# Coupling network of a two-layer macaron block: own PSUM banks for layers 2 and 3, another order on three engines, coupling row a step later

## The diff under test

From step 3 on, each of the four blocks of layer 2 and each of the two blocks of layer 3 has a bank of its own; the four banks of U and V, free by then, serve for it (`f0_bank`). The first block of layer 2 waits for h1 two blocks at a time, not for all eight. From step 3 on PE runs layer 3 of the step before behind two blocks of layer 2 instead of one, and ACT interleaves h1, h2 and h3 in another order. DVE computes the row of step i - 2, not i - 1, in step i, between the second and the third of the four parts of the mix; the rows 9 and 10 come directly before the final pass of groups 0 and 1.

```diff
--- before.py
+++ after.py
@@ -464,16 +464,31 @@
             i = T.matmul(v, w, xn[:, (c + 4) % 8, :], start=(c == 0), stop=(c == 7))
         i.then_inc(*s["f0uv"].up(call, t, m))
 
+    def f0_bank(self, i, name, m):
+
+        if i < 3:
+            return self.pb[4 + m % 2] if name == "h2" else self.pb[6]
+        if name == "h2":
+            return self.pb[4 + m] if m < 2 else self.pbig[:, (m - 2) * 512:(m - 1) * 512]
+        return self.pbig[:, 1024:1536] if m else self.pb[6]
+
     def pe_f0_h2(self, call, i, m):
         s, T, sb = self.s, self.T, self.sb
-        ps = self.pb[4 + m % 2]
-        if m == 0:
-            T.wait_ge(s["f0h1"].sem, s["f0h1"].at(call, i, 7))
-            if i == 0:
-                T.wait_ge(s["f0w_cn2"].sem, s["f0w_cn2"].at(call))
-        if i or m >= 2:
-            T.wait_ge(s["f0h2"].sem, s["f0h2"].at(*((call, i, m - 2) if m >= 2 else (call, i - 1, 2 + m))))
+        ps = self.f0_bank(i, "h2", m)
+        if i == 0 and m == 0:
+            T.wait_ge(s["f0w_cn2"].sem, s["f0w_cn2"].at(call))
+        if i < 3 and m >= 2:
+            T.wait_ge(s["f0h2"].sem, s["f0h2"].at(call, i, m - 2))
+        elif i > 3:
+            T.wait_ge(s["f0h2"].sem, s["f0h2"].at(call, i - 1, m))
+        elif i and m < 2:
+            T.wait_ge(s["f0h2"].sem, s["f0h2"].at(call, i - 1, 2 + m))
+        elif i == 3:
+            T.wait_ge(s["f0u"].sem, s["f0u"].at(call, 3, 7))
+            T.wait_ge(s["f0v"].sem, s["f0v"].at(call, 3, 7))
         for c in range(NCH):
+            if m == 0 and c % 2 == 0:
+                T.wait_ge(s["f0h1"].sem, s["f0h1"].at(call, i, c + 1))
             j = T.matmul(ps, sb["cn2"][:, c, m * 128:(m + 1) * 128], sb[f"f0h1b{i % 2}"][:, c, :], start=(c == 0), stop=(c == 7))
         j.then_inc(*s["f0h2mm"].up(call, i, m))
 
@@ -484,10 +499,14 @@
             T.wait_ge(s["f0w_cn3"].sem, s["f0w_cn3"].at(call))
             T.wait_ge(s["lx_var"].sem, s["lx_var"].at(call, 3))
         for m in range(2):
-            if i or m:
+            if i > 3:
+                T.wait_ge(s["f0h3"].sem, s["f0h3"].at(call, i - 1, m))
+            elif i == 3 and m:
+                T.wait_ge(s["f0v"].sem, s["f0v"].at(call, 3, 7))
+            elif i or m:
                 T.wait_ge(s["f0h3"].sem, s["f0h3"].at(*((call, i, 0) if m else (call, i - 1, 1))))
             for c in range(4):
-                j = T.matmul(self.pb[6], sb["cn3"][:, c, m * 128:(m + 1) * 128], sb[f"f0h2b{i % 2}"][:, c, :], start=(c == 0), stop=(c == 3))
+                j = T.matmul(self.f0_bank(i, "h3", m), sb["cn3"][:, c, m * 128:(m + 1) * 128], sb[f"f0h2b{i % 2}"][:, c, :], start=(c == 0), stop=(c == 3))
             j.then_inc(*s["f0h3mm"].up(call, i, m))
 
     def pe_f0_z(self, call, i):
@@ -542,9 +561,11 @@
                     if i == 2 and m in (0, 1):
                         self.pe_f0_gc(call, 2 + m)
             self.pe_f0_h2(call, i, 0)
-            if i:
+            if 0 < i < 3:
                 self.pe_f0_h3(call, i - 1)
             self.pe_f0_h2(call, i, 1)
+            if i >= 3:
+                self.pe_f0_h3(call, i - 1)
             self.pe_f0_h2(call, i, 2)
             if i:
                 self.pe_f0_z(call, i - 1)
@@ -593,17 +614,17 @@
         if m == 0 and i >= 2:
             S.wait_ge(s["f0h3mm"].sem, s["f0h3mm"].at(call, i - 2, 1))
         S.wait_ge(s["f0h2mm"].sem, s["f0h2mm"].at(call, i, m))
-        S.activation(sb[f"f0h2b{i % 2}"][:, m, :], self.pb[4 + m % 2], AF.Gelu, bias=sb["bias_cn2"][:, m:m + 1]).then_inc(*s["f0h2"].up(call, i, m))
-
-    def act_f0_h3(self, call, i):
+        S.activation(sb[f"f0h2b{i % 2}"][:, m, :], self.f0_bank(i, "h2", m), AF.Gelu, bias=sb["bias_cn2"][:, m:m + 1]).then_inc(*s["f0h2"].up(call, i, m))
+
+    def act_f0_h3(self, call, i, m):
         s, S, sb = self.s, self.S, self.sb
-        if i:
-            S.wait_ge(s["f0zmm"].sem, s["f0zmm"].at(call, i - 1))
-        else:
-            S.wait_ge(s["lx_n"].sem, s["lx_n"].at(call, 3, 3))
-        for m in range(2):
-            S.wait_ge(s["f0h3mm"].sem, s["f0h3mm"].at(call, i, m))
-            S.activation(sb["f0h3b"][:, m, :], self.pb[6], AF.Gelu, bias=sb["bias_cn3"][:, m:m + 1]).then_inc(*s["f0h3"].up(call, i, m))
+        if m == 0:
+            if i:
+                S.wait_ge(s["f0zmm"].sem, s["f0zmm"].at(call, i - 1))
+            else:
+                S.wait_ge(s["lx_n"].sem, s["lx_n"].at(call, 3, 3))
+        S.wait_ge(s["f0h3mm"].sem, s["f0h3mm"].at(call, i, m))
+        S.activation(sb["f0h3b"][:, m, :], self.f0_bank(i, "h3", m), AF.Gelu, bias=sb["bias_cn3"][:, m:m + 1]).then_inc(*s["f0h3"].up(call, i, m))
 
     def act_f0_th(self, call, i):
         s, S, sb = self.s, self.S, self.sb
@@ -639,41 +660,51 @@
                 self.act_f0_xsq(call, 1)
             if m == 4:
                 self.act_f0_xinv(call, 1)
-        for i in range(12):
-            if i < 3:
-                for m in range(4):
-                    if i == 2 and m in (0, 1, 2):
-                        self.act_f0_gc(call, m + 1)
-                    self.act_f0_uv(call, i + 1, m)
-                    if m == 0 and i < 2:
-                        self.act_f0_xsq(call, i + 2)
-            elif i < 11:
+        for i in range(3):
+            for m in range(4):
+                if i == 2 and m in (0, 1, 2):
+                    self.act_f0_gc(call, m + 1)
+                self.act_f0_uv(call, i + 1, m)
+                if m == 0 and i < 2:
+                    self.act_f0_xsq(call, i + 2)
+            self.act_f0_h2(call, i, 0)
+            if i < 2:
+                self.act_f0_xinv(call, i + 2)
+            if i:
+                self.act_f0_h3(call, i - 1, 0)
+                self.act_f0_h3(call, i - 1, 1)
+            self.act_f0_h2(call, i, 1)
+            self.act_f0_h2(call, i, 2)
+            if i:
+                self.act_f0_th(call, i - 1)
+            self.act_f0_h2(call, i, 3)
+            for m in range(4, NCH):
+                self.act_f0_uv(call, i + 1, m)
+        for i in range(3, 12):
+            more = i < 11
+            if more:
                 self.act_f0_h1(call, i + 1, 0)
                 self.act_f0_h1(call, i + 1, 1)
             self.act_f0_h2(call, i, 0)
-            if i < 2:
-                self.act_f0_xinv(call, i + 2)
-            if 3 <= i < 11:
+            if more:
                 self.act_f0_h1(call, i + 1, 2)
                 self.act_f0_h1(call, i + 1, 3)
-            if i:
-                self.act_f0_h3(call, i - 1)
             self.act_f0_h2(call, i, 1)
-            if 3 <= i < 11:
+            if more:
                 self.act_f0_h1(call, i + 1, 4)
+            self.act_f0_h3(call, i - 1, 0)
+            if more:
+                self.act_f0_h1(call, i + 1, 5)
+            self.act_f0_h3(call, i - 1, 1)
+            if more:
+                self.act_f0_h1(call, i + 1, 6)
             self.act_f0_h2(call, i, 2)
-            if 3 <= i < 11:
-                self.act_f0_h1(call, i + 1, 5)
-            if i:
-                self.act_f0_th(call, i - 1)
+            if more:
+                self.act_f0_h1(call, i + 1, 7)
+            self.act_f0_th(call, i - 1)
             self.act_f0_h2(call, i, 3)
-            if 3 <= i < 11:
-                self.act_f0_h1(call, i + 1, 6)
-                self.act_f0_h1(call, i + 1, 7)
-            if i < 3:
-                for m in range(4, NCH):
-                    self.act_f0_uv(call, i + 1, m)
-        self.act_f0_h3(call, 11)
+        self.act_f0_h3(call, 11, 0)
+        self.act_f0_h3(call, 11, 1)
         self.act_f0_th(call, 11)
 
 
@@ -757,34 +788,38 @@
             V.tensor_tensor(al, al, sb["tmpb"], ALU.subtract).then_inc(*r.up(call, i, 3))
             V.tensor_tensor(be, be, c, ALU.add).then_inc(*s["f0row"].up(call, i))
 
-    def dve_f0_mix(self, call, i):
+    def dve_f0_mix_start(self, call, i):
         s, V, sb = self.s, self.V, self.sb
         cyc, t = i // 4, i % 4
-        U, W, b = sb[f"f0U{t}"], sb[f"f0V{t}"], s["f0b"]
+        b = s["f0b"]
         V.wait_ge(s["f0row"].sem, s["f0row"].at(call, i - 4))
         if s["f0pre"].n:
             V.wait_ge(s["f0pre"].sem, s["f0pre"].n)
         if cyc == 2:
             V.tensor_copy(sb["f0a"], sb["f0al"][:, t, :]).then_inc(*b.up(call, i, "a"))
         V.tensor_copy(sb["f0b"], sb["f0be"][:, t, :]).then_inc(*b.up(call, i, "b"))
-        a2 = sb["f0a"].unsqueeze(1).to_broadcast([128, 2, GRP])
-        b2 = sb["f0b"].unsqueeze(1).to_broadcast([128, 2, GRP])
         V.wait_ge(b.sem, b.n)
         V.wait_ge(s["f0v"].sem, s["f0v"].at(call, t, 7))
         V.wait_ge(s["f0u"].sem, s["f0u"].at(call, t, 7))
-        for k in range(4):
-            pre, tmp = sb[f"f0pre{k % 2}"], sb["f0tmp"]
-            ks = slice(2 * k, 2 * k + 2)
-            if i > 4 or k >= 2:
-                V.wait_ge(s["f0h1"].sem, s["f0h1"].at(*((call, i, 2 * k - 3) if k >= 2 else (call, i - 1, 2 * k + 5))))
-            V.tensor_tensor(pre, W[:, ks, :], b2, ALU.mult).then_inc(*b.up(call, i, k, 0))
```

(82 more changed lines are left out.)

## The computation

```python
def _coupling_net(h, w1, b1, w2, b2, w3, b3, w4, b4):   # 1024 -> 1024 -> 512 -> 256 -> 1
    h = _gelu(h @ w1 + b1)
    h = _gelu(h @ w2 + b2)
    h = _gelu(h @ w3 + b3)
    return jax.nn.sigmoid(h @ w4 + b4)
...
    out = x
    for _ in range(NUM_CYCLES):                         # 3
        tf = _coupling_net(out, ...)
        combined = 0.7 * gf + 0.3 * tf
        coupling = BASE_COUPLING + adaptive_range * (combined - 0.5) * 2.0
        out = out + coupling * _twist(out)
...
x = x + 0.5 * _L0_ffn_ref(_layernorm(x), ...)           # call "a"
x = x + _L0_attn_ref(_layernorm(x), ...)
x = x + 0.5 * _L0_ffn_ref(_layernorm(x), ...)           # call "b"
# layer 1: feed-forward, attention, feed-forward (not touched)
```

## Baseline

| what | before |
|---|---|
| median of 3 runs | 3301.39 us (3296.49 to 3584.93) |
| the profiled execution | 3298.96 us |
| its span, slowest of 8 cores | 3297.4 us (3264.3 to 3297.4) |
| PE busy | 2420.4 us, 73% |
| DVE busy | 1568.5 us, 48% |
| ACT busy | 1301.7 us, 39% |
| PE in layer 2 (L477), 768 matmuls | 209.7 us busy, mean 429 ns; idle before it 44.4 us, most of it until ACT's h1 (36.1) |
| PE in layer 3 (L490), 192 matmuls | 64.1 us busy, mean 468 ns; idle before it 82.0 us, most of it until ACT's h3 (80.0) |

### Profiler output for the unedited kernel

How to read it: one execution, slowest core, us unless ns; L and a number is a source line. 1 busy time by engine, 2 the same in 40 slices (tenths; PEclk the granted TensorE clock), 3 DMA queues, 4 the chain that set the end, 5 groups by cost and what they waited for, 6 DMA issues and landing times.

```text
span 3297.4 us, 34394 instructions; the slowest of 8 cores (3264.3 to 3297.4 us)
## 1 busy us (share of the span) xinstructions
PE 2420.4 (73%) x11480; PEld 1011.5 (31%) x11480; DVE 1568.5 (48%) x2383; ACT 1301.7 (39%) x1823; POOL 88.5 (3%) x129
## 2 busy tenths in 40 slices
PE   4877516778450678725999995796867885899998
PEld 1332202334120233212444442332312221344443
DVE  3534753113654543583675562664323211756754
ACT  2335413654000334512353241455546783523521
POOL 0000000000111000000000000000000000000000
PEclk8998858889775889866999997898989998899999
DMA  6000374775566410125011006422130024310100
GB/s 136 26 26 1 102 180 101 218 224 182 159 195 186 93 52 1 51 107 174 1 52 51 8 19 113 58 37 57 23 67 1 10 41 107 119 52 1 52 26 26
DMA packets 153805, 258.43 MB, mean 78 GB/s; under 512 B 41379, under 2 KB 68131, under 8 KB 153636
## 3 DMA queue, kind: packets, MB, share of 16 engines
q1 hardware_dynamic: 93268, 194.36, 18.8%
q0 software_dynamic: 60368, 61.87, 10.5%
HBM read 234.19 MB, written 58.72 MB: 89 GB/s over the span
## 4 chain that ended last, share of the span: by engine, by line
PE 54%; DMA 16%; DVE 12%; ACT 10%; issue 6%; SPq 1%; DVEq 0%; ACTq 0%; POOLq 0%; POOL 0%
PE pbig L1779 14%; PE pb L1795 8%; PE pbig L1795 5%; ACT a1P L1532 5%; PE pb L477 4%; PE pb L1384 4%; PE pbig L461 3%; PE pbig L464 3%; PE pb L1474 2%; DMA wfcq_d<-qout 2%; DMA xs_a<-a1xr 2%; PE pb L1426 2%; DMA a0xt<-xs_a 2%; DMA wprq_d<-qout 2%; DMA cn<-cn_w 2%
## 5 line engine op out<-in xcount | busy, mean ns | idle before, releaser
L1779 PE MATMUL pbig<-lnx,wfcq 128*128 128x512 bf16 x2048 | 447.3, 381 | 8.4 <-DVE lnx L1891 8.4
L1532 ACT ACTIVATE a1P<-pbig,a1neg 128x1024 bf16<-128x1024 f32 (+1 forms) x320 | 309.3, 982 | 206.7 <-PE pbig L1454 202.5
L1795 PE MATMUL pb<-gs,wprq 128*128 128x512 bf16 x1280 | 280.2, 379 | 0.0
L1779 PEld LDWEIGHTS pbig<-lnx,wfcq 128*128 128x128 fp8e4 x2048 | 201.1, 98 | 253.2 <-issue 14.2
L477 PE MATMUL pb<-f0h1b,cn 128*128 128x512 bf16 x768 | 209.7, 429 | 44.4 <-ACT f0h1b L588 36.1
L1847 ACT ACTIVATE g<-pbig 128x512 bf16<-128x512 f32 x256 | 151.9, 596 | 150.1 <-PE pbig L1779 150.0
L1474 PE MATMUL pb<-a1P,a1v 128*64 128x512 bf16 (+3 forms) x640 | 124.2, 376 | 114.6 <-ACT a1P L1532 51.6
L1924 DVE TENSOR_TENSOR accq<-accq,gsq 128x1024 f32<-128x1024 f32 x120 | 146.8, 1224 | 56.3 <-ACT gsq L1834 56.0
L1795 PEld LDWEIGHTS pb<-gs,wprq 128*128 128x128 fp8e4 x1280 | 125.2, 98 | 153.7 <-issue 4.6
L461 PE MATMUL pbig<-xn,cn 128*128 128x512 bf16 x512 | 128.4, 396 | 57.0 <-DVE xn L708 34.3
L1795 PE MATMUL pbig<-gs,wprq 128*128 128x512 bf16 x768 | 169.7, 379 | 0.0
(11 more groups left out here) (259 smaller groups left out, 3591.1 us busy)
## 6 DMA issues: line engine op xcount, KB each, us to landing
qst<-wfcT SPq DMA_DIRECT2D x64, 512.0 KB, 5.5
qst<-wprT SPq DMA_DIRECT2D x64, 512.0 KB, 4.5
xs_a<-f0fx SPq DMA_DIRECT2D x8, 2048.0 KB, 7.0
xt<-xs_a SPq DMA_DIRECT2D x8, 2048.0 KB, 8.9
f0fx<-xT SPq DMA_DIRECT2D x4, 2048.0 KB, 10.6
a0xt<-xs_a SPq DMA_DIRECT2D x4, 2048.0 KB, 20.5
a0xr<-xs_a POOLq DMA_DIRECT2D x4, 2048.0 KB, 11.0
xs_b<-a0xr POOLq DMA_DIRECT2D x4, 2048.0 KB, 11.3
```

The source lines that it names most:

```text
L1532: S.activation(sb[f"a1P{i % 4}"][:, :, o:GRP], src, AF.Exp, bias=sb["a1neg"][:, t % 2, p:p + 1], scale=0.125).then_inc(*s["a1exp"].up(i))
L1779: i = T.matmul(fcb[m % 3], sb["wfcq"][:, c, m * 128:(m + 1) * 128], lnx[:, c, :], start=(c == 0), stop=(c == 7))
L1795: i = T.matmul(prb[m % 3], sb["wprq"][:, c, m * 128:(m + 1) * 128], sb["gs"][:, c, :], start=(c == 0), stop=(c == 31))
```

## Timing with the edit

Change in run time: -2.8%.

The median is 3213.93 us, before 3301.39 us. The ratio to the kernel before is 0.9722 (95% interval 0.9679 to 0.9765), which is 92 us of 3301 less (78 to 106). The change is faster. Some executions of every kernel, such as one of 3475.81 us here, run longer on the cores of one die at a lower granted clock: the ratios leave them out, and the traces are read on cores without this.

What follows compares the result with a forecast made beforehand. No engine was taken as the limit, but a circle of waits; opened, DVE and ACT load remains. Savings of 39 and 34 us, plus about 3 per call, made 79, shaved to 73: 3228 us, range 3203 to 3262.

Steps and rivals of the forecast that it cites:

- one circle opened in three places: Coupling stages: DVE, PE and ACT wait in one circle; late row, own banks with new order, and h1 pairs open it.
- Steps of the second cycle at 10.8 us: Three steps per call, two operations per mix, taken as bound by ACT and PE: 10.8 us each.
- Steps of the third cycle at 12.6 us: Four steps per call at 12.6 us each: DVE's load of 10.8 us and some stalls in the ring of pre buffers.
- The stalls that were to come from the two pre buffers: Ring of two pre buffers between DVE and ACT: some stalls, counted within 12.6 us a step above DVE's 10.8.
- 3 us a call because the last rows come sooner before the final pass: End of each call: last rows ready sooner before the final pass, about 3 us more saved per call.
- 6 us taken off the gain for unseen stalls: Whole kernel: the summed saving of 79 us was shaved to 73 for stalls not seen.
- the three openings: Mix starting from an earlier row; a bank per layer 3 half, behind two layer 2 blocks; first block following h1 in pairs.
- The counter-case: PE keeps falling to the lower clock: all matmuls slow, about 3298 us; half, about 3255; within 2% overall given 0.33.

## Review

### Why the prediction was right, and where its terms were off

**The cause.** In steps 3 to 11 of the coupling stages no engine was full: of 120.73 us (first call, core 3, from the layer-4 matmuls inside step 3 to those inside step 10) PE was busy 84.16, ACT 66.97 and DVE 63.97. The time went into two closed loops of waits. In one, DVE's row (the new al and be) waits for ACT's tanh, DVE's mix (al * U + be * V) comes after the row, ACT's h1 after the mix, and PE's layers after h1. In the other, PE waits for ACT to empty the banks of layers 2 and 3, and ACT for PE to fill them. The change cuts both, and the stretch falls to 75.8 us. Each cut alone gives about half. On core 1, with only DVE's late row (the row of step i - 2 in the middle of the mix) the two calls lose 47.4 us, with only the banks and the new orders of PE and ACT 50.0, with both 87.8; with all but the banks they lose 63.4. So the prediction's mechanism, waits cut down to the load of the engines, is right. But it told of one circle opened in three places, and the runs show two: with one cut, the other sets the step, at 13.5 us with the late row alone and 14.5 us (third cycle) with the row put back, where the whole change has 9.6 us in the second cycle and 11.7 in the third.

Part of the gain came with PE's clock: the same matmuls kept PE busy 84.16 us before and 66.57 after, at granted clocks of 0.83 and 0.97. The clock alone is not the cause: with the late row alone it was 1.00 in the four steps of the third cycle, and they took 54.00 us, while the whole change took 46.95 us at 0.96. How much of the 44.9 us is due to faster matmuls and how much to waits that are gone, these runs do not separate.

**The forecast of 3228 us** (range 3203 to 3262; measured 3213.93) was 14 us too slow, and its terms missed in both directions (steps below are core 1, first call):

- *Steps of the second cycle at 10.8 us.* They took 9.6 us on average (28.7 us for three). They are bound by PE, which is busy 27.94 of 28.73 us at a granted clock of 0.99 and makes up 74% of the chain of waits there. The forecast reckoned PE at about 10 us a step and put 10.8; the 42 matmuls of an undisturbed step took 9.33.
- *Steps of the third cycle at 12.6 us.* They took 11.7 (46.95 us for four). That DVE is the limit there was right: it is busy 42.62 of 46.95 us and waits for no other engine, and with two operations in the mix, not three (the product al * U left out), the four steps fell to 40.36 us. The stalls that were to come from the two pre buffers hit ACT (7.4 us over the four steps), not DVE.
- *3 us a call because the last rows come sooner before the final pass.* None, on core 3: from the layer-4 matmuls inside step 10 to the last store it took 69.44 us before and 69.42 us after. The last row starts sooner only because everything before it ends sooner.
- *6 us taken off the gain for unseen stalls.* There were none to take it for.

The windows of the three steps of the second cycle (columns: stretch, its length, busy us and count of PE, PEld, DVE, ACT, POOL, granted clock, DMA share, GB/s), and ACT's wait for DVE's mix over the four of the third (us in total, times, longest), changed kernel, core 1:

```profile
256.01:284.74 28.73, 27.94 (x128) 12.21 (x127) 20.18 (x33) 26.98 (x45) 0.00 (x0) 0.99 0.00 1
```

```profile
ACT f0h1b L609 <- DVE f0pre L822: 7.4, 4, 3.1
```

In sum, 83 us were forecast for the seven steps and 75.7 to 76.1 came: some 7 us a call more gain, which is the whole miss of 14 us. The 6 us of the last rows, which never came, and the 6 us taken off without need cancel, and that is luck.

**One of the three openings was none.** The prediction counted the first block of layer 2 following h1 in pairs. With the old wait for all eight blocks put back into the changed kernel, the stretch took 75.33 and 76.03 us, against 75.68 and 76.11. In the changed kernel ACT finishes the last h1 before PE comes to that block: at step 7 the last h1 ended at 286.3 us and the block began at 286.9 (timeline, core 1).

```profile
285.56 0.72 ACT L609 ACTIVATE f0h1b<-f0pre,bias_cn 128x512 bf16<-128x512 bf16 x1
...
286.89 3.62 PE L492 MATMUL pb<-f0h1b,cn 128*128 128x512 bf16 x16
```

**The counter-case did not come.** PE was to keep falling to the lower clock, for a step near 18 us. In the stretch the granted clock went from 0.83 to 0.97 of full, near the upper of its two levels (2.4 GHz). The idle time of PE shrank to some 2 us per step in the third cycle (8.4 us over its four steps), but that is not the reason by itself: with the late row alone PE idled 4.1 us per step there, and the clock was 1.00. The prediction also misnamed the steps between its two marks: they are 3 to 10, not 4 to 11. They are seven steps all the same, three of the second kind and four of the third, so the sum stands.

**The chain changed hands.** The shares of the chain of waits over the four steps of the third cycle, in the kernel before and the changed one:

```profile
by line: PE pb L477 32.4%; ACT f0h1b L588 13.2%; issue 12.8%; PE pb L490 9.8%; ACT f0h2b L596 4.6%; ACT f0h3b L606 3.2%; DVE f0pre L787 2.9%; DVE f0pre L780 2.8%; DVE tmpb L749 2.8%; DVE f0tmp L786 2.5%; ACT tmpa L617 2.4%; DVE tmpa L748 2.
```

```profile
by line: issue 24.3%; DVE f0tmp L821 20.8%; DVE f0pre L822 13.7%; DVE f0pre L815 13.6%; DVE tmpb L780 5.9%; DVE tmpa L779 4.8%; DVE f0be L782 3.9%; ACT f0h1b L609 2.9%; DVE f0a L799 2.7%; DVE f0b L800 2.2%; DVE f0be L789 1.5%; ACT f0h3b L62
```

Before, all three engines take turns in it, which is what a loop of waits looks like. After, 69% of it is on lines of DVE and 24% is "issue", time in which the engine waited for nothing that the profile shows: an engine at its own limit.

The Trainium skill, Perfetto Trace Analysis, section Optimizing Tensor Performance, says under Matmuls that independent groups of matmuls should rotate through PSUM banks so that emptying one overlaps with filling the next. The trace agrees: the banks are worth 24.4 us in the two calls. The same page, section Identifying Performance Opportunities, says to find the most-contended engine, by occupancy for VectorE and ScalarE and by other measures for TensorE, and to optimize it first. By itself this would not have found the gain here: before, no engine was busy more than 70% of the stretch (PE, 84.16 of 120.73 us), and none was given less to do. The gaps and what released them, to which the same section turns next, did show it.

**What stays open.** The order of PE and the order of ACT were not tried apart; together, with the wait by pairs, they gave 16 us on top of the late row. The measured 92 us and the 87 to 88 us seen in the stretches agree within the interval; whether the rest is real can't be told.

### What to carry to other kernels

When three engines of a stage are each busy 50 to 70% and the chain of waits goes round all of them, look for closed loops and add the load per step of each engine: if all loops are cut, the fullest engine tells what the step can come to (here DVE in the third cycle, 10.8 us before the change, and 11.7 reached). Where two loops run side by side, cutting one gives only part, because the other then sets the step; try the cuts alone and together before judging either. A value that is needed only some steps later can be computed a step later, in the middle of other work, and its wait leaves the loop (here 29.9 us of DVE's waits in four steps).

### What the runs showed of the hardware

PE kept the upper clock through some of the gaps that the prediction feared. With the late row alone PE was busy only 37.54 of 54.00 us in the third cycle, with waits of 2.25 and 1.86 us in each step, and the granted clock there was 1.00. With the row put back and the rest of the change kept, the layer-4 matmuls waited 13.5 us for ACT over four steps, up to 3.9 us at a time, and the clock was 0.86 (windows of the third cycle on core 1, first with the late row alone, then with the row put back; columns: stretch, its length, busy us and count of PE, PEld, DVE, ACT, POOL, granted clock, DMA share, GB/s):

```profile
298.05:352.05 54.00, 37.54 (x169) 15.83 (x168) 42.93 (x71) 37.90 (x60) 0.00 (x0) 1.00 0.24 79
```

```profile
307.29:366.26 58.97, 44.24 (x168) 17.85 (x169) 43.29 (x73) 37.42 (x61) 0.00 (x0) 0.86 0.24 72
```

The same number of matmuls took 37.54 and 44.24 us of PE: the lower clock cost 6.7 us of slower matmuls there, beside the waits themselves.

Set side by side over the four steps of the third cycle (before on core 3, the others on core 1), the clock goes roughly with the longest single wait of PE and not with the share of time that PE is busy:

| kernel | PE busy | longest wait of PE, us | granted clock |
|---|---|---|---|
| before | 68% | 4.6 | 0.81 |
| whole change, row put back | 75% | 3.9 | 0.86 |
| whole change, banks put back | 76% | 4.0 | 0.88 |
| whole change | 82% | 3.4 | 0.96 |
| late row alone | 70% | 2.3 | 1.00 |
| whole change, two operations in the mix | 91% | 1.5 | 1.00 |

No single wait decides it, though. In the kernel before, the same wait of 2.25 us stood before eight matmuls that took 1.89 us at 343.10 us, and before eight that took 3.57 us one step earlier (timeline, core 3):

```profile
325.44 3.57 PE L477 MATMUL pb<-f0h1b,cn 128*128 128x512 bf16 x8 [2.25 <-ACT f0h1b L588]
```
